# Attention phase of a gated cross-attention and MoE block: V product by 32-column groups, later readers, batch-wide logits, fp32 Q, K and V

**Trace summary.** One profiled execution on the slowest core, in us unless ns is written; L12 is line 12 of the kernel. 1 busy time (PEld: TensorE's weight loads), 2 busy tenths in 40 slices (PEclk: granted clock), 3 DMA queues, 4 the chain that ended last, 5 costly groups with the idle time before them and its releaser, 6 DMA issues.

```text
span 2700.8 us, 44779 instructions
## 1 busy us (share of the span) xinstructions
PE 2597.4 (96%) x14593; PEld 2315.3 (86%) x14593; DVE 1074.0 (40%) x2478; ACT 1056.1 (39%) x2035; POOL 592.1 (22%) x964
## 2 busy tenths in 40 slices
PE   5999999999993999999999999999999999999998
PEld 4999998999993889889889988988988898898897
DVE  4776776777762423312411421331241232123111
ACT  2554455455541433423423432342342343234222
POOL 2253444454534111111001111101100110110000
PEclk7998999999996999999999999999999999999999
DMA  9666565566542422411411421240142132123011
GB/s 215 211 175 168 167 179 156 170 175 176 168 122 64 137 47 75 102 23 33 123 39 32 110 65 27 70 107 17 30 127 44 32 102 72 28 67 94 6 16 20
DMA packets 208740, 255.77 MB, mean 95 GB/s; under 512 B 39664, under 2 KB 107024, under 8 KB 208528
## 3 DMA queue, kind: packets, MB, share of 16 engines
q1 hardware_dynamic: 186336, 211.06, 27.4%
q0 software_dynamic: 22192, 42.15, 8.7%
HBM read 176.41 MB, written 76.76 MB: 94 GB/s over the span
## 4 chain that ended last, share of the span: by engine, by line
PE 67%; DMA 0%; DVE 0%; ACT 0%; POOL 0%; SPq 0%; issue 0%; POOLq 0%; DVEq 0%; ACTq 0%
PE h_ps L63 11%; PE h_ps L65 11%; PE h_ps L64 11%; PE y_ps L65 11%; PE y_ps L64 11%; PE y_ps L63 11%; PE t_ps L1154 1%; DMA b_rows<-in_b 0%; POOL out_rows L1036 0%; POOLq L846 0%; ACT y_sb L1064 0%; DVE xT_lo L1097 0%; DVE w_lo L1103 0%; SPq L966 0%; SPq L968 0%
## 5 line engine op out<-in xcount | busy, mean ns | idle before, releaser
L1128 DVE TENSOR_TENSOR h_lo<-h,h_hi 128x384 fp32r<-128x384 f32 (+1 forms) x384 | 232.2, 605 | 1283.6 <-ACT h_hi L1081 1283.6
L1080 ACT ACTIVATE h<-h_ps,b1T 128x384 f32<-128x384 f32 (+1 forms) x384 | 237.0, 617 | 1169.6 <-PE h_ps L65 1169.6
L63 PE MATMUL h_ps<-xT_hi,w_lo 128*128 128x384 f32 (+1 forms) x1536 | 546.2, 356 | 2.6 <-DVE xT_lo L1097 1.5
L65 PE MATMUL h_ps<-xT_hi,w_hi 128*128 128x384 f32 (+1 forms) x1536 | 546.3, 356 | 0.0
L64 PE MATMUL h_ps<-xT_lo,w_hi 128*128 128x384 f32 (+1 forms) x1536 | 544.6, 355 | 0.0
L63 PE MATMUL y_ps<-w_hi,h_lo 128*128 128x512 f32 x1280 | 505.7, 395 | 0.0
L65 PE MATMUL y_ps<-w_hi,h_hi 128*128 128x512 f32 x1280 | 503.6, 393 | 0.0
L64 PE MATMUL y_ps<-w_lo,h_hi 128*128 128x512 f32 x1280 | 502.5, 393 | 0.0
L1036 POOL DMA_INDIRECT out_rows<-y_sb,give x80 | 132.8, 1660 | 882.3 <-ACT y_sb L1064 865.2
L63 PEld LDWEIGHTS h_ps<-xT_hi,w_lo 128*128 128x128 f32 x1536 | 289.4, 188 | 36.1 <-issue 5.1
L64 PEld LDWEIGHTS h_ps<-xT_lo,w_hi 128*128 128x128 f32 x1536 | 289.0, 188 | 30.8
(11 more groups left out here) (142 smaller groups left out, 3040.7 us busy)
## 6 DMA issues: line engine op xcount, KB each, us to landing
staged<-in_w SPq DMA_DIRECT2D x256, 256.0 KB, 2.8
ctx_sb<-in_ctx SPq DMA_DIRECT2D x16, 1024.0 KB, 7.1
x_sb<-in_x SPq DMA_DIRECT2D x16, 1024.0 KB
k_stack<-k_parts SPq DMA_DIRECT2D x64, 256.0 KB, 5.0
q_stack<-q_parts SPq DMA_DIRECT2D x64, 256.0 KB, 4.6
x_again<-in_x SPq DMA_DIRECT2D x64, 256.0 KB, 4.0
out_rows<-x SPq DMA_DIRECT2D x64, 256.0 KB, 2.5
xn_table<-xn SPq DMA_DIRECT2D x64, 256.0 KB, 2.2
```

What stands on the lines that cost most here:

```text
L63: nc.tensor.matmul(out, w_lo, x_hi, start=start, stop=False)
L65: return nc.tensor.matmul(out, w_hi, x_hi, start=False, stop=stop)
L1080: nc.scalar.activation(h[:, g % 2, 0:n], h_ps[:, g % 2, 0:n], ACT.Relu, bias=bias)
L1128: nc.vector.tensor_tensor(h_lo[:, g % 2, 0:n], h[:, g % 2, 0:n], h_hi[:, g % 2, 0:n].bitcast(F32), ALU.subtract).then_inc(h_lo_set, 1)
```

**Starting point.**

- time, three runs: 2718.42, 2730.94, 2730.32 us; median 2730.32 us
- span of the profiled execution: 2700.8 us (its own run's time isn't listed apart from the three)
- TensorE matmul busy: 2597.4 us, 96%
- TensorE weight loads busy: 2315.3 us, 86%
- VectorE, ScalarE, GpSimd busy: 1074.0, 1056.1, 592.1 us
- DMA: 255.77 MB, mean 95 GB/s

**Reference program.**

```python
x = x + tanh(g_xattn) * xattn(layernorm(x), ctx, mask)
x = x + tanh(g_ffn) * moe(layernorm(x))

# xattn, b=16, s=512, h=4 heads, d=32
q = (q_in @ Wq).reshape(b, s, 4, 4, 32).sum(axis=3); k = kv_in @ Wk; v = kv_in @ Wv
attn = softmax(where(mask, q @ k.T, -inf) / sqrt(32))
return concat_heads(attn @ v) @ Wo
# moe: 8 experts, top 2, capacity 1280, rows beyond it dropped
logits = x @ gate_w + gate_b; topk_pn = normalised top 2 of softmax(logits)
slot = rank of the token at its expert (cumsum over tokens)
out += share * (relu(xin @ w1[e] + b1[e]) @ w2[e] + b2[e])
```

**Modification.** The V product is turned round: V's 32 columns of one head are the weights, the transposed probabilities of two query blocks (256 columns) are streamed, and the four heads write four groups of 32 partitions of one bank. It is done once per half batch, as soon as all 8 units of the half are turned, and the units' order is changed so that the heads of a half come together. The reciprocal of the row sums is widened, transposed and multiplied in behind the product; the output is then already transposed. Q, K and V are each made by one fp32 product instead of three fp32r ones, so the transposed inputs are kept whole and not as high and low parts; K and Q are still split, and their parts are copied from SBUF to SBUF by 32 transfers a batch, with no stop in HBM. The logits of a whole batch are made by four products on four column groups, one for each quarter of the width, and summed by a second small product. Each step has a slot of its own, a slot behind what it reads, and a batch's steps may reach into the second batch behind it.

Core of the diff:

```diff
+HALVES = 2
+HQ = NT // HALVES
+HU = UNITS // HALVES
+DVE_TURNS = (0, 6, 11, 13, 14)
-        xT = (sb("xT_hi", [P, ND, S], F32R), sb("xT_lo", [P, ND, S], F32R))
-        cT = (sb("cT_hi", [P, ND, S], F32R), sb("cT_lo", [P, ND, S], F32R))
+        xT = sb("xT", [P, ND, S])
+        cT = sb("cT", [P, ND, S])
-        pT_sb = sb("pT_sb", [P, 2, S])
+        pT_sb = sb("pT_sb", [P, HALVES, KVH, NT, HQ * P])
...
+        A_AT = [[0], [1], [2], [3], [4, 5], [6], [7], [7], [8], [9, 10], [12, 13, 14, 15]]
+        A_OUT = [1, 2, 3, 4, 6, 7, 8, 8, 9, 11, 16]
+        def unit(u):
+            half, rest = divmod(u, HU)
+            h, i = divmod(rest, HQ)
+            return half * HQ + i, h, half, i
+        T_WEIGH = [11, 18]
+        T_MULT = [12, 20]
+        T_Y = [14, 16, 22, 24]
+        T_XT = [28, 29, 30, 31]
+        T_L4, T_L4_OUT, T_LOGIT = 33, 34, 35
...
+            def stack(n, to, of, parts, j, stacked):
+                since(sp, a_lo, n * len(LOWS) + LOWS.index(j) + 1, passed)
+                for g, part in enumerate(parts):
+                    for h in range(KVH):
+                        sp.dma_start(to[g * HD:(g + 1) * HD, h].bitcast(F32),
+                                     of[part][h * HD:(h + 1) * HD].bitcast(F32)).then_inc(stacked, 16)
...
 # TensorE: V, Q and K of the next batch
-                        for c in range(ND):
-                            last = product(nc, bank, w_hi[:, c], w_lo[:, c], x_hi[:, c], x_lo[:, c],
-                                           c == 0, c == ND - 1)
+                elif what == "v":
+                    for c in range(ND):
+                        last = nc.tensor.matmul(bank[:, part * P:(part + 1) * P], cT[:, c, part * P:(part + 1) * P],
+                                                wv_raw[:, c], start=(c == 0), stop=(c == ND - 1))
+                else:
+                    of, w, j_of = (xT, wq_sum, J_X) if what == "q" else (cT, wk_raw, J_C)
+                    for c in range(part * ND // 2, (part + 1) * ND // 2):
+                        pe.wait_ge(a_hi, n * NA + j_of + c + 1)
+                        last = nc.tensor.matmul(bank, w[:, c], of[:, c], start=(c == 0), stop=(c == ND - 1))
 # TensorE: logits
-                        for c in range(ND):
-                            last = nc.tensor.matmul(logit_ps, xn2T[:, c], gate_w[:, c],
-                                                    start=(c == 0), stop=(c == ND - 1))
+                        for c in range(ND):
+                            last = nc.tensor.matmul(y_ps[c * HD:(c + 1) * HD, :], gate_w[:, c], xn2T[:, c],
+                                                    start=True, stop=True)
+                        for t in range(NT):
+                            last = nc.tensor.matmul(ring_bank("C", 0)[:, t * E:(t + 1) * E], l4[:, t * P:(t + 1) * P], pick[:],
+                                                    start=True, stop=True)
 # TensorE: V product
-                        for t in range(NT):
-                            last = nc.tensor.matmul(o_ps[:, h * HD:(h + 1) * HD], pT_sb[:, u % 2, t * P:(t + 1) * P],
-                                                    v_sb[pp][:, t, h * HD:(h + 1) * HD],
-                                                    start=(t == 0), stop=(t == NT - 1))
+                        for t in range(NT):
+                            for h in range(KVH):
+                                last = nc.tensor.matmul(o_bank[h * HD:(h + 1) * HD, half], v_sb[pp][:, t, h * HD:(h + 1) * HD],
+                                                        pT_sb[:, half, h, t], start=(t == 0), stop=(t == NT - 1))
 # VectorE
-                            nc.vector.tensor_tensor(lo, bank, hi.bitcast(F32), ALU.subtract).then_inc(a_lo, 1)
+                        if j in LOWS:
+                            hi, lo = k_flat if j == J_K else q_flat
+                            nc.vector.tensor_tensor(lo[:], ring_bank("A", j), hi[:].bitcast(F32), ALU.subtract)\
+                                .then_inc(a_lo, 1)
+                        nc.vector.tensor_tensor(oT[:], o_bank[:, half], invT[:], ALU.mult).then_inc(oT_set, 1)
```

More of the change, by code:

```diff
@@ L244, in ring_free, with ring_at, ring_bank @@
+        def ring_at(what, k):
+            return next(r for r, user in enumerate(RING) if user[:2] == (what, k))
+        def ring_bank(what, k):
+            return a_ps[:, RING[ring_at(what, k)][2]]
+        def ring_free(eng, what, k, b):
+            r = ring_at(what, k)
+            bank = RING[r][2]
             while True:
-                r -= 2
-                what, k = RING[r % len(RING)]
+                r -= 1
+                what, k, at = RING[r % len(RING)]
+                if at != bank:
+                    continue
@@ L249, in ring_free @@
                     return
-                seq = {"A": of + 1, "X": of if k == 0 else of - 1, "R": of - 1}[what]
+                seq = {"A": of + 1, "X": of - 1, "C": of - 2, "R": of - 2}[what]
                 if not isinstance(seq, int) or 0 <= seq < BATCHES:
                     break
[L253 to L256, removed]
+            if what == "A" and k in LOWS:
+                since(eng, a_lo, seq * len(LOWS) + LOWS.index(k) + 1)
+            elif what == "A":
+                since(eng, a_hi, seq * NA + k + 1)
             elif what == "X":
                 since(eng, xn2T_set, seq * NT + k + 1)
+            elif what == "C":
+                since(eng, logits_set, seq + 1)
             else:
                 since(eng, gate_step, (seq + 1) * GD + 7)
-        k_parked, q_parked = (nc.dram_tensor(n, [2, P, S], F32, kind="Internal").ap() for n in ("k_parts", "q_parts"))
         x_v = a["x"].rearrange("b (t p) d -> b p t d", p=P)
@@ L271, in bodies @@
         def bodies(emit, eng):
[L274 to L290, removed]
-            return None
@@ L293, in normalises @@
-        def normalises(b, slot, slots=1):
-            at = slot - (9 if isinstance(b, int) and b < 0 else S_X)
+            emit(-1, 1, False, False, False, True)
+            emit(0, 0, True, False, False, True)
+            emit(1, 1, True, True, False, True)
+            with eng.Fori(0, 5) as i:
+                emit(i * 2 + 2, 0, True, True, True, True)
+                emit(i * 2 + 3, 1, True, True, True, True)
+            emit(BATCHES - 4, 0, True, True, True, True)
+            emit(BATCHES - 3, 1, True, True, True, True)
@@ new lines, in bodies, with due @@
+            emit(BATCHES - 2, 0, True, True, True, True)
+            emit(BATCHES - 1, 1, True, True, True, False)
+            emit(BATCHES, 0, False, True, True, False)
+            emit(BATCHES + 1, 1, False, False, True, False)
+        def due(slot, b, par, lives, slots):
+            for back, live in enumerate(lives):
+                if live and slot + back * UNITS in slots:
+                    return slots.index(slot + back * UNITS), b - back, (par + back) % 2
+            return None
@@ new lines, in leaves, with turned_by, await_turned @@
+        def leaves(slot, b, par, main, nxt):
+            return [(j, b + 1 - at // UNITS, par if at // UNITS else 1 - par) for j, at in enumerate(A_OUT)
+                    if at % UNITS == slot and (main if at // UNITS else nxt)]
+        def turned_by(u):
+            part = u + 1
+            n_dve = sum(t < part for t in DVE_TURNS)
+            return part - n_dve, n_dve
+        def await_turned(eng, b, u):
+            n_act, n_dve = turned_by(u)
+            since(eng, pT_act, b * (UNITS - len(DVE_TURNS)) + n_act)
+            since(eng, pT_dve, b * len(DVE_TURNS) + n_dve)
@@ L298, in normalises @@
+        def normalises(b, slot, slots):
+            if isinstance(b, int) and b < 0:
+                slots = [t + 7 for t in slots] if len(slots) > 1 else [13]
+                return [(1, slots.index(slot))] if slot in slots else []
             live = not isinstance(b, int) or b + 2 < BATCHES
-            return [(b + 2, at)] if live and 0 <= at < slots else []
+            return [(b + 2, slots.index(slot))] if live and slot in slots else []
         block = ctx.enter_context(nc.Block())
@@ L327, in emit @@
                         sp.dma_start(tab_t[TOKENS // P + s], zeros[:]).then_inc(padded, 16)
[L328 to L342, removed]
+                    if isinstance(b, int) and b < 0 and s == 2:
+                        sp.wait_ge(xn_set, NT)
+                        sp.dma_start(x_sb[:], x_v[1]).then_inc(x_in, 16)
+                    if s == (15 if isinstance(b, int) and b < 0 else T_LOAD) and \
+                            not (isinstance(b, int) and b + 3 >= BATCHES):
+                        since(sp, xn_set, (b + 3) * NT, passed)
+                        sp.dma_start(x_sb[:], x_v[b + 3]).then_inc(x_in, 16)
+                    if s == 5 and not (isinstance(b, int) and b + 2 >= BATCHES):
+                        since(sp, a_made, n * NA + J_C + ND, passed)
+                        sp.dma_start(ctx_sb[:], c_v[b + 2]).then_inc(ctx_in, 16)
```

(184 more changed lines are left out.)

366 lines of the change are left out of this document (148 added, 218 removed).

**Effect.** The edit saved 3.4% of the run time.

The changed kernel takes 2632.22 us (median of 4) against 2728.14 us before: a ratio of 0.9663, 95% interval 0.9642 to 0.9684. The profiled execution before, with a span of 2700.8 us, was shorter than every timed run of that kernel, so the two traces show 69.9 us of the difference and not 96.

A forecast was written before the change was run, and what follows sets the result against it. TensorE was taken to bound attention: per batch 23 us removed, 26.6 added, less 9.2 from column groups overlapping two at a time; sixteen batches at about 5.6 us save 90 us, giving 2640 us, range 2570 to 2740.

The forecast's parts named there:

- TensorE bounds the phase: Attention phase, until about 866 us: TensorE is the bound, busy 390 of 400 us; VectorE has 295, ScalarE 211.
- The price of an fp32 instruction: TensorE's fp32 products, each two instructions: estimated 0.9 ns per column and instruction.
- Neighbouring groups run two at a time, the second instruction of one head beside the first of the next: V product and logits on 32-column groups: overlap takes off 9.2 us, so a batch falls by 5 to 6 us.
- four at a time: V product and logits: if four column groups run together, a batch falls by 10 us.
- TensorE then has slack, VectorE and ScalarE don't bind: Attention phase: VectorE loses low parts, ScalarE gains V and turned probabilities, about 30 us each a batch; neither binds.
- Clock: TensorE in the attention phase: granted clock given as 0.99 from 300 to 700 us, no change of it named.
- Start and tail change little: Before and after the attention batches: little change, no size given.
- The other side: TensorE's column groups do not overlap, all fp32 streams in line: 16 x 3.6 us more, 2788 us; slower 0.17.

**Why the prediction was right in its time, and where its steps missed.**

The prediction was 2640 us, 2570 to 2740, faster; measured were 2632 us. The direction came from the right cause, but two steps missed in opposite ways and nearly cancelled, so it is partly luck that the time came out so near.

**Main cause.** The attention phase was bound by TensorE, and its work fell, above all because the four heads' V products run at once on four 32-column groups of the array. In the changed kernel 32 such instructions take 1.86 us, so V takes 3.7 us a batch where it took 14.2. With the V product made without column groups, as many instructions of as many columns that each take the whole array, so that nothing runs beside them and the four heads add up in one result, the 32 take 6.72 us and the kernel takes 2734.13 us against 2628.71 us unaltered: the overlap alone is worth 105 us, more than the 88 us that the whole change gains on the same chip. The other parts of TensorE's work changed little: counted by the starts of the instructions, the logits went from 3.2 to 1.8 us a batch, Q and K from 5.6 to 6.5. No run puts the later readers back; before the change TensorE idled only 1.2 us a batch, so there was little waiting for them to remove, but whether they keep new waits away is not shown.

**TensorE bounds the phase: right before, only partly after.** From 300 to 700 us it was busy 390 of 400 us before the change and 355 after. Of V product put back into the changed kernel, six tenths to two thirds show: 85 us more, from the same instructions issued head by head, cost 49 us, and 156 us more, from the form without column groups, cost 105.

**The price of an fp32 instruction: a tenth too high.** The prediction estimated 0.9 ns per column. The V product without column groups gives 0.21 us for 256 columns, 0.82 ns each, and K's product 0.41 us for 512, 0.80 ns.

**"Neighbouring groups run two at a time, the second instruction of one head beside the first of the next": wrong, and the step that was mis-sized on the side of too little gain.** Four instructions run at once: their starts come in fours within 0.02 us, and 0.22 us lie between one four and the next. V takes 3.7 us a batch and not the 7.4 that two at a time would give. The prediction named four at a time too, at 10 us a batch, but its sum was built on two. With the heads put one behind the other the product did run two at a time for most of its length, took 4.52 us a half batch and made the kernel 49 us slower. The Trainium skill, "TensorE: Matmul & The Clock Gate", Part 3 on packing small matmuls, states that three column tiles measured 2.38 times the speed; this case goes the same way, 6.72 / 1.86 = 3.6 times with four. Counted by the starts of TensorE's instructions, V product, logits, Q and K took 14.2 + 3.2 + 5.6 = 23.0 us a batch before and take 3.7 + 1.8 + 6.5 = 12.0 us now, 11 us less, where the prediction had 5 to 6.

**"TensorE then has slack, VectorE and ScalarE don't bind": true of the two engines named, and the step that missed the loss.** Per batch TensorE's busy time fell by 8.2 us and its idle time rose by 3.7. Neither VectorE (253 of 400 us) nor ScalarE (259) is full, which is 27 and 28 us a batch where the prediction estimated about 30. What was left out is the way from Q's low part to the next batch's first score, which lies open once a batch is shorter, and which the sum put at nothing: 16 copies of 64 KB, issued one behind the other by SyncE in 10 us, with TensorE idle 70 us ahead of scores in the whole run, 4.4 us a batch (the kernel before: 9 us, once). Replacing the 16 copies by 4 of the same bytes (taken from other data) cut the wait ahead of scores from 30 to 3 us in 400 and brought 35 us; the rest moved to waits for the widened reciprocals and for the residual sums. Sending K and Q through HBM again, with everything else changed, made that idle time 146 us and the kernel 2709.01 us, 80 us slower and within 6 us of the kernel before on the same chip: with that way of K and Q nearly the whole gain is gone, although the direct copies' wait is itself a cost.

**Clock.** The prediction took full speed throughout. The granted clock fell from 0.99 to 0.96 from 300 to 700 us. Behind seven of the nine waits ahead of a batch's first score in that stretch the next 4 us had a clock of 0.50 to 0.68; behind two waits of 2.2 and 2.3 us they had 1.00. On 38.4 us of work the lower clock is about 1.2 us a batch. The 11 us counted from starts less this 1.2 leave 9.8; the trace has 8.2 us, and the difference of 1.6 us isn't resolved.

**Start and tail change little: right.** The first score starts at 53.9 us where it started at 54.7; from the last score to the first load of the expert phase's biases it is 55.9 us where it was 53.0.

**The other side.** The way to a slower kernel was 2788 us if all column groups, V's and the logits', stood in line. Built for the V product alone, that case is slower than the kernel before, by 0.56% and not by 2%: of the 156 us by which the product is longer 51 do not show.

What stays open: once Q's wait is gone, TensorE waits about 6 us for the residual sum four times in the run, until 216, 305, 393 and 483 us with Q in 4 copies. Just before each, VectorE stands still for as long, which ends in nothing that the profile shows (start, us, instruction, then in brackets the idle time before):

```profile
391.43 0.69 DVE L677 CUSTOM_DVE_ANT_0 probs<-score_ps,mask_bias 128x512 f32<-128x512 f32 x1 [5.86 <-issue]
```

The loop makes two batches a pass in five passes, so it turns four times, two batches apart; the batches written out behind it show no such wait. That fits a cost at the loop's turn, but no run tried to take it away.

**What to carry to other kernels.**

Where a product has 32 output rows per head, turn it so that each head writes its own 32-partition group, and issue the groups in turn, not one head after the other: the same instructions took 1.86 us in turn and 4.52 us in line. When the busiest engine is relieved, price the chains that were hidden behind it, the transfer queue first: count the time of issuing one by one, and what stands in front in the same queue. A sum that comes out right can hide two wrong terms; ask of each term what one instruction's start in the trace says.

**What the runs showed of the hardware that was not expected.**

- Issued head by head, the V product did not wait for one head to end: after four single steps two instructions started together in each, and the last four were alone: 4 + 24 / 2 + 4 = 20 steps in 4.52 us, 0.226 us each. The Trainium skill, "TensorE: Matmul & The Clock Gate", Part 3, states that matmuls start strictly in program order. By that rule only the three seams between heads could overlap: 29 steps, 6.6 us by this case's step. The measurement decides, and the records show which instructions started together. With the heads in turn and the clock at 1.00, four of the 32 instructions take 403 ns and not 379, and they are the first of each head. With one head behind the other, the four of 403 ns start at 415.28, 416.17, 417.07 and 417.96 us, each but the first beside the fifth of the eight instructions of the head before. V instructions under way in the 0.02 us from 415.85 us, heads in turn, and in the 0.01 us from 415.30, 416.15 and 416.20 us, heads in line (count: shortest/median/longest ns, first to last start):

```profile
L919 PE MATMUL o_bank<-pT_sb,v x4: 403/403/403, 415.8 to 415.8; 128*32 128x256 f32 x4
L919 PE MATMUL o_bank<-pT_sb,v x1: 403/403/403, 415.3 to 415.3; 128*32 128x256 f32 x1
L919 PE MATMUL o_bank<-pT_sb,v x1: 379/379/379, 416.0 to 416.0; 128*32 128x256 f32 x1
L919 PE MATMUL o_bank<-pT_sb,v x3: 379/379/403, 416.0 to 416.2; 128*32 128x256 f32 x3
```

  So an instruction for another column group started ahead of three earlier ones for the group that was busy.
- A copy of 64 KB from SBUF to SBUF holds SyncE's queue for 4.99 / 8 = 0.62 us and one of 256 KB for 4.07 / 4 = 1.02 us, both longer than one of 256 KB to or from HBM (0.32 to 0.56 us where K and Q go through HBM).
- After 4.26 us of idling TensorE ran on at the lower level, 0.50, from 408.5 to 411.5 us. Busy time and clock of the changed kernel ahead of the wait, behind it and later (the clock is the third number from the end; 0.50 is 1.2 GHz, 1.00 is 2.4):

```profile
396.00:403.00 7.00, 7.00 (x59) 6.65 (x58) 4.40 (x13) 5.10 (x13) 4.83 (x7) 1.00 0.51 118
408.00:412.00 4.00, 4.00 (x17) 3.26 (x16) 1.99 (x4) 1.41 (x3) 3.00 (x4) 0.57 0.77 142
415.00:420.00 5.00, 4.97 (x56) 3.76 (x57) 2.92 (x9) 2.92 (x8) 2.79 (x6) 1.00 0.54 189
```
